# Edge tensor product of a graph network: pairs of tiles, with the outer product formed after the transpose

### Which function is being tuned?

```python
wk = relu(edge_features @ k_w1 + k_b1) @ k_w2 + k_b2      # [E, 128]
wv = relu(edge_features @ v_w1 + v_b1) @ v_w2 + v_b2      # [E, 128]
# C: [64, 9, 128], sh: [E, 9], x_e: [E, 64] gathered rows of the node table
def tensor_product(x_e, sh, w, C):
    acc = sh[:, 0:1] * (x_e @ C[:, 0, :])
    for s in range(1, 9):
        acc = acc + sh[:, s:s + 1] * (x_e @ C[:, s, :])
    return acc * w
k = tensor_product(x[edge_dst], sh, wk, Cqk)
v = tensor_product(x[edge_dst], sh, wv, Cv)
attn = einsum('ehd,ehd->eh', q[edge_src], k)              # 8 heads of 16
```

### Which lines change?

Two tiles are now handled together. The node table is stored with each row twice (2 x 64 columns), a gather fetches both copies, and TensorE transposes the gathered 128x128 piece once per tile, straight from the gather's buffer. The sh factors are loaded for each block from a table by rows and spread over the partitions (two loads with 64 partitions each). VectorE multiplies the transposed rows in PSUM by them, for a pair of tiles in one instruction of 1280 columns. The high and low part are taken from that product in SBUF, also by pairs, as are the weights' copy and the products. The outer product is issued two pairs ahead. The number of sh and coefficient pieces stays the same. The diff, cut (the path for edges that come unsorted, and sizes, are left out):

```diff
-        p8_sh = c.take(NT * S10)
-        p8_xg = [c.take(D) for _ in range(G)]
+        p8_sh = [c.take(XC * U * P) for _ in range(2)]
...
-        p8_xs = [c.take(XC * P) for _ in range(4)]
+        p8_xs = [t[:, :, :].rearrange("p w d -> p (w d)")[:, 0:XC * 2 * P] for t in (agg, t1)]
...
-            sp.dma_start(d_x.rearrange("(w p) d -> p w d", p=P), x[:, :, :]).then_inc(S("st_x"), 16)
+            for r in range(2):
+                sp.dma_start(d_x.rearrange("(w p) d -> p w d", p=P)[:, :, r * D:(r + 1) * D], x[:, :, :]
+                             ).then_inc(S("st_x"), 16)
...
-                def both(table):
+                def both(table, table9):
                     for r in range(2):
+                        sp.dma_start(p8_sh[h][r * D:(r + 1) * D, :],
+                                     table9[ds(block, 1), r, :, :].rearrange("o c e -> (o c e)").partition_broadcast(D)
+                                     ).then_inc(S(f"ld_sh{h}"), 16)
...
+                    sp.wait_ge(S("xs_made"), it * 4 + 2 * h)
+                    hold(sp)
                     att_load(h, it * 2 + h)
-                    v_store(h, ds(it * G + (h * U - G), U), it * G + (h * U - G + U + 2))
+                    v_store(h, ds(it * G + (h * U - G), U), it * 4 + 2 * h)
...
-                    pool.wait_ge(S("xs_made"), i + U)
+                    pool.wait_ge(S("xs_tr"), (i - G + U) // 2)
...
-            act.sem_inc(S("w_out"), 1)
-
-            def xs_out(j, i):
-                act.wait_ge(S("xs_tr"), i + 5)
-                act.wait_ge(S("tp_mm"), i + 1)
-                nc.scalar.activation(xh[j % 2][:, :], psf[:, (j % 2) * 1024:(j % 2) * 1024 + XC * P], ACT.Copy
-                                     ).then_inc(S("xt_out"), 1)
-
-            def w_out(j, i):
-                act.wait_ge(S("w_mm"), i + 1)
-                act.wait_ge(S("kv_made"), i + 1)
-                nc.scalar.activation(p8_wk[j % 2], ps[:, 4, 0:2 * OK], ACT.Copy).then_inc(S("w_out"), 1)
+            act.sem_inc(S("w_out"), 2)
+
+            def xs_out(p, n):
+                act.wait_ge(S("xs_made"), n + 3)
+                act.wait_ge(S("tp_mm"), n + 1)
+                nc.scalar.activation(xh[p % 2][:, :], p8_xs[p % 2], ACT.Copy).then_inc(S("xt_out"), 1)
+
+            def w_out(p, n):
+                act.wait_ge(S("w_mm"), n + 1)
+                act.wait_ge(S("kv_made"), n + 1)
+                nc.scalar.activation(p8_wk[p % 2], ps[:, 2 + p % 2, :], ACT.Copy).then_inc(S("w_out"), 1)
...
-                for j in range(G):
-                    if not (last and j == G - 1):
-                        xs_out(j + 1, it * G + (j + 1))
-                    if j == 0:
+                for p in range(G // 2):
+                    n = it * 4 + p
+                    if not (last and p >= 2):
+                        xs_out(p, n + 2)
+                    if p == 0:
                         att_high(1, it * 2 + 1, it)
-                    if j == 2:
-                        act.wait_ge(S("w_mm"), it * G + 1)
+                    if p == 1:
+                        act.wait_ge(S("w_mm"), it * 4 + 1)
                         hid_out(1, it * 2 + 1)
-                    if j == 4 and not last:
+                    if p == 2 and not last:
                         att_high(0, it * 2 + 2, it + 1)
-                    if j == 6 and not last:
-                        act.wait_ge(S("w_mm"), it * G + U)
+                    if p == 3 and not last:
+                        act.wait_ge(S("w_mm"), it * 4 + 2)
                         hid_out(0, it * 2 + 2)
-                    w_out(j, it * G + j)
-
-            xs_out(0, 0)
+                    w_out(p, n)
...
-            dve.sem_inc(S("xs_made"), G)
+            dve.sem_inc(S("xs_made"), 2)
             dve.sem_inc(S("q_used"), G)
             dve.sem_inc(S("kv_made"), 2)
-            dve.sem_inc(S("xl_made"), 2)
-
-            def outer(j, i, it):
-
-                dve.wait_ge(S(f"g_x{j}"), it * 16 + (16 * (NB // 2) + 16))
-                dve.wait_ge(S("xs_tr"), i + 1)
-                V.tensor_tensor(p8_xs[j % 4].rearrange("p (s d) -> p s d", d=D),
-                                p8_xg[j].unsqueeze(1).to_broadcast([P, S10, D]),
-                                p8_sh[:, ds(i * S10, S10)].unsqueeze(2).to_broadcast([P, S10, D]), ALU.mult
+
+            def outer(p, n, turn, again=True):
+
+                dve.wait_ge(S("xs_tr"), n + 1)
+                if again:
+                    dve.wait_ge(S("xl_made"), n - 1)
+                if p % 2 == 0:
+                    dve.wait_ge(S(f"ld_sh{p // 2}"), turn * 32 + 32)
+                at = p % 2 * 2 * P
+                V.tensor_tensor(p8_xs[p % 2].rearrange("p (c e) -> p c e", e=2 * P),
+                                ps[:, p % 2, 0:2 * P].unsqueeze(1).to_broadcast([P, XC, 2 * P]),
+                                p8_sh[p // 2].rearrange("p (c e) -> p c e", e=U * P)[:, :, at:at + 2 * P], ALU.mult
                                 ).then_inc(S("xs_made"), 1)
 
-            def low_part(j, i):
-
-                dve.wait_ge(S("xt_out"), i + 1)
-                dve.wait_ge(S("tp_mm"), i + 1)
-                V.tensor_tensor(xl[j % 2][:, :], psf[:, (j % 2) * 1024:(j % 2) * 1024 + XC * P],
-                                xh[j % 2][:, :].bitcast(f32), ALU.subtract).then_inc(S("xl_made"), 1)
-
-            def products(j, i, it, first):
-
-                dve.wait_ge(S("w_out"), i + 2)
-                if not first:
-                    dve.wait_ge(S(f"st_v{j // U}"), it * 16)
-                dve.wait_ge(S("tp_mm"), i + 3)
-                V.tensor_tensor(p8_kv[:, j * 2 * OK:(j + 1) * 2 * OK], ps[:, 6 + j % 2, 0:256], p8_wk[j % 2], ALU.mult
+            def low_part(p, n):
+
+                dve.wait_ge(S("xt_out"), n + 1)
+                dve.wait_ge(S("xs_made"), n + 3)
+                dve.wait_ge(S("tp_mm"), n + 1)
+                V.tensor_tensor(xl[p % 2][:, :], p8_xs[p % 2], xh[p % 2][:, :].bitcast(f32), ALU.subtract
+                                ).then_inc(S("xl_made"), 1)
+
+            def products(p, n, it, first):
+
+                dve.wait_ge(S("w_out"), n + 3)
+                if not first and p % 2 == 0:
+                    dve.wait_ge(S(f"st_v{p // 2}"), it * 16)
+                dve.wait_ge(S("tp_mm"), n + 3)
+                V.tensor_tensor(p8_kv[:, p * 4 * OK:(p + 1) * 4 * OK], ps[:, 6 + p % 2, :], p8_wk[p % 2], ALU.mult
                                 ).then_inc(S("kv_made"), 1)
 
             def q_times_k(h, i, it):
 
                 for j in range(h * U, (h + 1) * U):
                     dve.wait_ge(S(f"g_q{j}"), it * 16 + 16)
-                dve.wait_ge(S("kv_made"), i + (U + 2))
+                dve.wait_ge(S("kv_made"), it * 4 + (2 * h + 4))
...
             def dve_tiles(it, first, last):
-                for j in range(G):
-                    i = it * G + j
-                    if j < G - 2:
-                        outer(j + 2, i + 2, it)
+                for p in range(G // 2):
+                    n = it * 4 + p
+                    i = it * G + 2 * p
+                    if p < 2:
+                        outer(p + 2, n + 2, it)
                     elif not last:
-                        outer(j + 2 - G, i + 2, it + 1)
-                    if not (last and j == G - 1):
-                        low_part(j + 1, i + 1)
-                    if j == U:
+                        outer(p - 2, n + 2, it + 1)
+                    if not (last and p == 3):
+                        low_part((p + 1) % 4, n + 1)
+                    if p == 2:
                         q_times_k(0, i - U, it)
-                    elif j == 0 and not first:
+                    elif p == 0 and not first:
                         q_times_k(1, i - U, it - 1)
-                    if j == 1:
+                    if p == 0:
                         att_low(1, it * 2 + 1)
-                    if j == 3:
+                    if p == 1:
                         hid_low(1, it * 2 + 1)
-                    if j == 5 and not last:
+                    if p == 2 and not last:
                         att_low(0, it * 2 + 2)
-                    if j == 7 and not last:
+                    if p == 3 and not last:
                         hid_low(0, it * 2 + 2)
-                    products(j, i, it, first)
-                    if not (first and j < U) and j % U == 1:
-                        head_sums(i - (U + 1))
-
-            outer(0, 0, 0)
-            outer(1, 1, 0)
+                    products(p, n, it, first)
+                    if p % 2 == 0 and not (first and p == 0):
+                        head_sums(i - U)
+
+            outer(0, 0, 0, False)
+            att_low(0, 0)
+            outer(1, 1, 0, False)
...
-            def xs_transpose(j, i):
-                pe.wait_ge(S("xs_made"), i + (G + 1))
-                pe.wait_ge(S("xl_made"), i + 1)
-                o = (j % 2) * 1024
-                for c_ in range(XC):
```

(198 more changed lines are left out.)

### Where does the old version spend its time?

How to read it: one execution, slowest core, us unless ns; L and a number is a source line. 1 busy time by engine, 2 the same in 40 slices (tenths; PEclk the granted TensorE clock), 3 DMA queues, 4 the chain that set the end, 5 groups by cost and what they waited for, 6 DMA issues and landing times. The chain is left out here.

```text
span 5404.6 us, 110027 instructions
## 1 busy us (share of the span) xinstructions
PE 4605.5 (85%) x30416; PEld 3572.9 (66%) x30417; DVE 4282.8 (79%) x8799; ACT 1590.9 (29%) x3428; POOL 2937.0 (54%) x2713
## 2 busy tenths in 40 slices
PE   0999988989898778699999999999999990677767
PEld 0344444444444378599999999999999980456532
DVE  4588888888888755599999999999999987676641
ACT  0211122222222133344444444444444440000000
POOL 2477777777777400477777777777777750000000
PEclk9899999999999989799999999999999995798868
DMA  1101111111112244433333222222222231443325
GB/s 35 60 18 30 30 41 41 41 53 41 65 53 65 22 161 146 91 82 82 82 82 82 82 82 82 82 82 81 82 82 82 82 86 39 129 120 110 106 104 199
DMA packets 305272, 420.14 MB, mean 78 GB/s; under 512 B 68429, under 2 KB 198669, under 8 KB 295486
## 3 DMA queue, kind: packets, MB, share of 16 engines
q1 hardware_dynamic: 225982, 311.56, 17.8%
q0 software_dynamic: 79232, 107.90, 9.5%
HBM read 311.35 MB, written 107.88 MB: 78 GB/s over the span
## 5 line engine op out<-in xcount | busy, mean ns | idle before, releaser
L1339 PE MATMUL ps<-area 128*128 128x512 bf16 (+4 forms) x9545 | 1917.0, 341 | 292.5 <-DVE area L1266 87.5
L1339 PEld LDWEIGHTS ps<-area 128*128 128x128 bf16 (+1 forms) x9545 | 999.4, 135 | 1040.8 <-DVE area L1266 168.7
L620 POOL DMA_INDIRECT area<-d_xw,area x880 | 1146.1, 1302 | 415.1 <-DVE r_area L973 206.7
L637 POOL DMA_INDIRECT area<-d_x,src_t x784 | 831.4, 1061 | 556.6 <-DVEq L158 318.0
L643 POOL DMA_INDIRECT area<-d_q,dst_t x784 | 834.6, 1064 | 302.4 <-issue 200.9
L965 DVE TENSOR_SCALAR area<-area,srcc_t 128x3125 bf16<-128x3125 f16 x880 | 915.3, 1040 | 70.7 <-PEq L1392 46.4
L1339 PE MATMUL ps<-c_a,xh 128*128 128x256 f32 x3920 | 970.8, 283 | 0.0
L724 ACT ACTIVATE xh<-ps 128x640 fp32r<-128x640 f32 x784 | 554.0, 707 | 1155.4 <-PE ps L1343 1039.1
L1343 PE MATMUL ps<-ident,area 128*128 128x128 f32 (+1 forms) x4681 | 680.2, 276 | 232.4 <-DVE area L944 55.0
L1339 PE MATMUL ps<-c_b,xh 128*128 128x256 f32 x3136 | 784.6, 283 | 0.0
L1339 PEld LDWEIGHTS ps<-c_a,xh 128*128 128x128 f32 x3920 | 746.3, 190 | 0.0
(11 more groups left out here) (288 smaller groups left out, 5188.2 us busy)
## 6 DMA issues: line engine op xcount, KB each, us to landing
area<-d_adj SPq DMA_DIRECT2D x50, 1562.5 KB, 6.5
area<-d_v SPq DMA_DIRECT2D x220, 256.0 KB, 2.6
d_v<-area SPq DMA_DIRECT2D x197, 256.0 KB, 2.3
area<-in_edge_attr SPq DMA_DIRECT2D x392, 128.0 KB, 2.8
d_adj<-area SPq DMA_DIRECT2D x25, 1562.5 KB, 5.4
area<-d_xw,area POOLq DMA_INDIRECT x880
area<-d_x,src_t POOLq DMA_INDIRECT x784
area<-d_q,dst_t POOLq DMA_INDIRECT x784, 2.8
```

The source lines that it names most:

```text
L620: pool.indirect_dma_start(out=p3_msg[j * U + k], out_offset=None, in_=d_xw, in_offset=bass.IndirectOffsetOnAxis(ap=p3_idx[j][:, k:k + 1], ...
L637: pool.indirect_dma_start(out=p8_xg[t % G], out_offset=None, in_=d_x, in_offset=bass.IndirectOffsetOnAxis(ap=src_t[:, t:t + 1], axis=0)).t ...
L1339: return nc.tensor.matmul(out, lhsT, rhs, start=start, stop=stop, **kw)
```

### How long did it take before?

| what | value |
|---|---|
| time, median of 3 runs | 5409.31 us |
| profiled execution, its own time | 5406.64 us |
| its span in the trace | 5404.6 us |
| TensorE matmul busy, whole span | 4605.5 us (85%) |
| VectorE busy | 4282.8 us (79%) |
| GpSimd busy | 2937.0 us (54%) |
| ScalarE busy | 1590.9 us (29%) |
| first and last node gather of the edge loop start | 2218.0 and 4418.0 us |
| HBM traffic, mean | 78 GB/s |

### What happened to the run time?

New time over old: 1.2091, so slower.

The changed kernel takes 6540.98 us (median of four runs, 6535.55 to 6553.29) against 5410.05 us (four runs) before: ratio 1.2091, 95% interval 1.2063 to 1.2119. It is slower by 1131 us.

A forecast was written before the change was run, and what follows sets the result against it. A ring of waits through the gathers was taken to bound the edge loop: 13.6 us a block plus about 0.5 for delayed landings, 14.2 us, 3.0 more than before, over 196 blocks about 590 us: 6,000 us, range 5,740 to 6,250.

The forecast's parts named there:

- the ring that was priced: Edge loop: a once-per-block chain of waits from query product through gathers and outer product to the next, 13.6 us.
- landings delayed by the added loads: Edge loop: extra spherical-harmonic loads, 1.3 MB a block, should make gathered rows arrive another 0.5 us or so later.
- landing and transposes: Edge loop, between the sixth gather and the outer product: 2.1 us for rows to land, 0.35 for transposes.
- the six gathers: GpSimd's queue, after the query buffers are released: six gathers were to take 7.1 to 7.6 us a block.
- the other ring: Hidden layer's low part, ready only after the pair before is multiplied: would hold TensorE once a block; no size given.
- TensorE's work: Edge loop: 78 matmuls of 0.12 us left per block, about 9.4 us.
- The matmuls per block: TensorE in the edge loop: four of five transposes per tile go, leaving 78 matmuls of 94.
- the rival case in which no ring binds: Gathers run farther ahead; GpSimd's eight gathers, 10.7 us, set the block: 5,300 us; faster was given 0.06.

### Why was the forecast wrong?

**What the measured outcome came from.** The change is slower by 1131 us because ScalarE works its queue in order, and the change put a long wait there ahead of work that TensorE needs. ScalarE's rounding of the outer product (its high part) now runs two pairs of tiles ahead into two buffers, so it must wait for the tensor product that is just running. The preparation of the hidden layer that makes the edge weights, and the copy of these weights, need none of that, yet are issued behind it. So TensorE ends a pair, ScalarE rounds for 1.27 us, prepares for 0.6 to 1.3 us, VectorE takes a low part for 0.7 us, and TensorE has stood still 2.45 us or 3.02 us, after each of the two pairs of a block (four tiles). Moving those preparations ahead of the rounding, with the gathers' order as it was, took 526 us off (6540.98 to 6015.44 us; ratio to before 1.2091 to 1.1065). What was left had stood hidden behind these stops. With the node rows gathered one block ahead as well the kernel took 5764.57 us, and with the copy of the weights also ahead of the rounding 5409.52 us, ratio 0.9999 to before. The later moves do not work by themselves: the node rows alone left the ratio at 1.2073, and all of ScalarE's work ahead of the rounding, with the gathers as they were, at 1.1218. The Trainium skill (TensorE: Matmul & The Clock Gate, section "Architectural detail: the array is 16× 32×32, not 1× 128×128") says that "ACT/DVE are strict FIFO"; the trace agrees, since ScalarE stood 6.46 us before the rounding, and the preparation of 0.6 us behind it started only after that.

**The direction was right, and the ring that was priced came second.** The forecast was slower, 6,000 us within 5,740 to 6,250, by a ring, that is a chain of steps across the engines that closes on itself once per block: release of the query buffers, four query and two node gathers, landing, transposes, outer product, low part, query product, 13.6 us plus about 0.5 us for landings delayed by the added loads. In the changed kernel the pieces are there: the query product ends at 3011.20 us, the sixth gather at 3018.65, the transposes run at 3020.89. But the outer product then starts only at 3024.81, 3.5 us after the transposes, since VectorE stands 3.56 us waiting for ScalarE's relu and takes the hidden layer's low part first. The measured block of 17.05 us less these 3.5 is 13.5, close to the sum, so the ring had slack and did not decide. With the gathers reordered and nothing else the time stayed at ratio 1.2073. Once ScalarE's two preparations were ahead, the block was 14.2 us, the forecast's own figure, TensorE waited for node rows 295.5 us in 1600, and reordering the gathers then took off another 251 us. So the ring was sized right and was the second limit. That the figure agrees to a tenth is in part luck: the 0.5 us for delayed landings did not show, since the way from the sixth gather's end to the outer product took 2.4 us where landing and transposes were put at 2.45; instead the six gathers took 8.1 us where 7.1 to 7.6 was reckoned.

**The step that failed** is the one that called the other ring "shorter": the hidden layer's low part, ready only after the pair before is multiplied. It was said to hold TensorE once a block, and never summed. From the rows of the trace before it could have been (between 2400 and 4200 us; mean ns behind the busy time):

```profile
L724 ACT ACTIVATE xh<-ps 128x640 fp32r<-128x640 f32 x640 | 452.3, 707 | 906.9 <-PE ps L1343 811.0 <-PE ps L1339 95.9
...
L740 ACT ACTIVATE hid_h<-ps,area 128x512 fp32r<-128x512 f32 x160 | 110.4, 690 | 0.0
```

Rounding 640 columns took 0.71 us and a relu 0.69 us. By an estimate from these, a rounding of 1280 columns, two relus and a low part come to some 3.3 us that TensorE waits, and the rounding of the edge features and their low part cost it a second stop at the next pair. Measured, the two stops are 3.02 and 2.45 us. Two pairs of 38 or 40 matmuls at 0.12 us plus these stops give 14.8 us, already above 13.6 and 14.2. What was not foreseen at all is the pace: after the longer stop the matmuls came every 0.21 us instead of 0.12 us at a granted clock of 0.50 (3008 to 3011 us), the lower of its two levels, and TensorE's work took 11.6 us where 9.4 was reckoned. 9.4 + 5.5 + 2.2 is the measured 17.1 us; by an estimate the granted clock of 0.90 over the block accounts for 1.7 of the 2.2 (a tenth of 17.05); where the rest went is not settled. 196 blocks times the 5.9 us above 11.2 is 1,156 us, close to the 1131 measured. The Trainium skill (TensorE: Matmul & The Clock Gate, section "What's actually happening") gives two clock levels, 1.2 and 2.4 GHz; the granted clocks of 0.50 and 1.00 in one block agree with them.

**What the change removed was real and could not be cashed.** The matmuls per block fell from 94 to 78, as forecast. In the kernel with all three orders mended (preparations and weights' copy ahead of the rounding, node rows one block ahead) TensorE rests 10% of the time and the block is still 11.2 us, because GpSimd's eight gathers then follow each other without a pause: 1241 us of gathers and 342 us of gaps in 1600. The forecast's estimate for that floor, the rival case in which no ring binds, 10.7 us, was a little low: a gather took 1.09 us on average there, not 1.04.

**The added traffic was not the cause.** The loop moved 138 GB/s against 81 before, and the kernel with all three orders mended moves 208 GB/s at the time of before. There its landings do show: TensorE, VectorE and ScalarE each wait for a DMA now and then (35, 96 and 133 us in 1600). Whether they would bind with a faster GpSimd was not tried.

### What carries over to other kernels?

When a stage is moved further ahead without more buffers, its wait becomes longer, and everything issued behind it on the same engine inherits that wait: place it last in its engine's turn. Sum every ring of waits that a new order closes, also the short-looking ones, and take the longest; a ring that is second still shows its full length once the first is opened. An edit that is worth nothing alone (the gathers' order, ratio 1.2073 for 1.2091) can be worth 251 us after another.

### What did the runs show of the hardware that was not expected?

A stop of 3 us per block cost TensorE more than its length: the matmuls behind it ran at 0.21 us each for some 3 us at a granted clock of 0.50, where the stop of 2.45 us in the same block was followed by matmuls at 0.12 us and a clock of 1.00. What makes the clock fall after the one and not after the other is not shown.

A gather that GpSimd issues in 0.94 us at its shortest took up to 2.2 us in the changed kernels, and the long ones ran beside certain instructions of VectorE. With both preparations ahead, between 2800 and 4000 us, 168 of 675 gathers took more than 1.2 us, and all 168 ran beside one of VectorE's low parts, which take both operands from SBUF; of the 506 that took at most 1.0 us, 68 did. That VectorE is the cause is not tested by a run.
